# Transformer prologue on one core: both embeds, then both projections, then both units' row maxima

## What was changed

Before, every engine's order was embed 0, norm 0, projection 0, embed 1, norm 1, the row maxima of units 0 and 1, projection 1. After, it is embed 0, embed 1, norm 0, projection 0, projection 1, maxima. Batch 1's input goes to `x2`, not to `hx`, so that both inputs are there at once, and the store of h 1 waits for that of h 0. The scaling of norm 0 moves from GpSimd to VectorE. Batch 1's norm is done inside projection 0: VectorE takes the statistics after part s = 0 and the variance after s = 1, ScalarE computes the root after s = 2, and VectorE ends the root and scales after s = 3. The embed and the norm get semaphores of their own. From batch 2 on the order is that of before. On SyncE's list, too, the loads of `qa` and `ka` for the first units now stand behind the stores of projection 1.

```diff
--- before.py
+++ after.py
@@ -353,12 +353,14 @@
 
 
         qk = [f"{a}{s}" for s in range(4) for a in ("c", "e", "r")]
-        f_pe = Steps(sem("front_pe"), ["et0", "et1", "h0", "h1", "h2", "h3", "x0", "x1", "x2", "x3"] + qk
+        e_pe, e_act = (Steps(sem(f"embed_{n}"), ["et0", "et1", "h0", "h1", "h2", "h3"]) for n in ("pe", "act"))
+        f_pe = Steps(sem("front_pe"), ["x0", "x1", "x2", "x3"] + qk
                      + [f"v{k}" for k in range(4)])
-        f_act = Steps(sem("front_act"), ["et0", "et1", "h0", "h1", "h2", "h3", "ln", "rs", "xh0", "xh1", "xh2", "xh3"]
+        f_act = Steps(sem("front_act"), ["xh0", "xh1", "xh2", "xh3"]
                       + [f"{a}{s}" for s in range(4) for a in ("hc", "mc", "he", "me")] + [f"v{k}" for k in range(4)])
         norm_steps = [f"ag{t}" for t in range(TILES)] + ["var", "n1", "n2", "n3", "n4"]
-        f_dve = Steps(sem("front_dve"), [f"st{t}" for t in range(TILES)] + norm_steps + ["xl0", "xl1", "xl2", "xl3"]
+        n_dve, n_act = Steps(sem("input_norm"), [f"st{t}" for t in range(TILES)] + norm_steps), Steps(sem("input_root"), ["ln", "rs"])
+        f_dve = Steps(sem("front_dve"), ["xl0", "xl1", "xl2", "xl3"]
                       + [f"{a}{s}" for s in range(4) for a in ("rc", "t1", "t2", "qe", "re")])
         f_norm, b_norm = (Steps(sem(f"{n}_normed"), [f"xn{t}" for t in range(TILES)]) for n in ("front", "back"))
         f_pool = Steps(sem("front_pool"), [f"{a}{s}" for s in range(4) for a in ("lc", "le")])
@@ -395,6 +397,9 @@
 
         block = ctx.enter_context(nc.Block())
 
+        def input_of(b):
+            return x2 if isinstance(b, int) and b == 1 else hx
+
         def norm_beside(b, q, left):
 
 
@@ -402,7 +407,7 @@
             if q < 2 and not at_first(b):
                 return b_dve, b_act, b - 1, h, x2
             if q >= 2 and left >= UB + UB - q:
-                return f_dve, f_act, b + 2, hx, hx
+                return n_dve, n_act, b + 2, hx, hx
             return None
 
         def in_order(eng, front1, norm, front2, maxima, attend, between, back):
@@ -411,12 +416,11 @@
 
 
             front1(0)
-            norm(f_dve, f_act, 0, hx, hx)
+            front1(1)
+            norm(n_dve, n_act, 0, hx, hx)
             front2(0)
-            front1(1)
-            norm(f_dve, f_act, 1, hx, hx)
+            front2(1)
             maxima()
-            front2(1)
 
             def batch(b, left):
                 for q in range(UB):
@@ -456,8 +460,10 @@
             rows = lambda name, b: keep[name].rearrange("(b t p) c -> b p t c", p=P, t=TILES)[b]
 
             def front1(b):
-                alone(sp, f_act.sem, f_act.by("h3", b), waited_sp)
-                sp.dma_start(rows("h", b), hx[:]).then_inc(h_stored.sem, 16)
+                alone(sp, e_act.sem, e_act.by("h3", b), waited_sp)
+                if isinstance(b, int) and b == 1:
+                    sp.wait_ge(h_stored.sem, h_stored.by(0))
+                sp.dma_start(rows("h", b), input_of(b)[:]).then_inc(h_stored.sem, 16)
 
             def front2(b):
                 for s in range(4):
@@ -539,7 +545,7 @@
         def _(pe):
             pe.wait_ge(first_loaded, 16 * 3)
             pe.wait_ge(const_made, 4)
-            for steps in (f_pe, m_pe, t_pe, a_st, a_pv, b_pe):
+            for steps in (e_pe, f_pe, m_pe, t_pe, a_st, a_pv, b_pe):
                 pe.sem_inc(steps.sem, steps.free)
 
             def embed_turn(b):
@@ -549,12 +555,12 @@
                 for half in range(2):
                     for x in range(4):
                         ins = pe.transpose(st[:, half, P * x:P * (x + 1)], emb[:, 4 * half + x, :], identf[:])
-                    ins.then_inc(f_pe.sem, 1)
+                    ins.then_inc(e_pe.sem, 1)
 
             def embed(b, old):
 
                 for k, bank in enumerate((2, 3, 0, 1)):
-                    pe.wait_ge(f_act.sem, f_act.by("et0" if k < 2 else "et1", b))
+                    pe.wait_ge(e_act.sem, e_act.by("et0" if k < 2 else "et1", b))
                     if old is not None:
                         pe.wait_ge(*((b_dve.sem, b_dve.by(f"p{bank_turn[k]}", old)) if bank_turn[k] % 2 else
                                      (b_act.sem, b_act.by(f"p{bank_turn[k]}", old))))
@@ -562,20 +568,22 @@
                         t = 2 * k + x
                         ins = pe.matmul(st[:, bank, C * x:C * (x + 1)], embT[:, P * t:P * (t + 1)], proj[:],
                                         start=True, stop=True)
-                    ins.then_inc(f_pe.sem, 1)
+                    ins.then_inc(e_pe.sem, 1)
 
             bank_turn = (0, 1, 2, 3)
 
             def front1(b):
                 if b:
-                    pe.wait_ge(f_act.sem, f_act.end(b - 1))
+                    pe.wait_ge(e_act.sem, e_act.end(b - 1))
                 embed_turn(b)
                 embed(b, None)
 
             def front2(b):
 
-                if isinstance(b, int) and b < 2:
-                    pe.wait_ge(f_act.sem, f_act.by("h3", b))
+                if at_first(b):
+                    pe.wait_ge(e_act.sem, e_act.by("h3", 1))
+                elif isinstance(b, int) and b == 1:
+                    pe.wait_ge(f_act.sem, f_act.end(0))
                 else:
                     pe.wait_ge(b_dve.sem, b_dve.by("a3", b - 2))
                 for n in range(4):
@@ -583,7 +591,7 @@
                     for x in range(4):
                         t = 4 * half + x
                         pe.wait_ge(f_norm.sem, f_norm.by(f"xn{t}", b))
-                        ins = pe.transpose(st[:, n, P * x:P * (x + 1)], hx[:, t, P * ct:P * (ct + 1)], identf[:])
+                        ins = pe.transpose(st[:, n, P * x:P * (x + 1)], input_of(b)[:, t, P * ct:P * (ct + 1)], identf[:])
                     ins.then_inc(f_pe.sem, 1)
                 readers = ("rc", "t1", "t2")
                 for s in range(4):
@@ -654,7 +662,7 @@
                 if q == 2:
 
                     if left >= UB + 2:
-                        pe.wait_ge(f_act.sem, f_act.by("h3", b + 2))
+                        pe.wait_ge(e_act.sem, e_act.by("h3", b + 2))
                     if not at_first(b):
                         pe.wait_ge(b_act.sem, b_act.end(b - 1))
                         pe.wait_ge(b_dve.sem, b_dve.end(b - 1))
@@ -744,7 +752,7 @@
                     for n, bank in enumerate((2, 3, 0, 1)):
                         half, ct = divmod(n, 2)
                         if new is not None and n >= 2:
-                            pe.wait_ge(f_act.sem, f_act.by(f"et{bank}", new))
+                            pe.wait_ge(e_act.sem, e_act.by(f"et{bank}", new))
                         for x in range(4):
                             ins = pe.transpose(st[:, bank, P * x:P * (x + 1)], x2[:, 4 * half + x, P * ct:P * (ct + 1)], identf[:])
                         ins.then_inc(b_pe.sem, 1)
@@ -752,7 +760,7 @@
                     embed(new, old)
                 if old is not None:
                     if new is not None:
-                        pe.wait_ge(f_act.sem, f_act.by("h0", new))
+                        pe.wait_ge(e_act.sem, e_act.by("h0", new))
                     pe.wait_ge(b_act.sem, b_act.by("p2", old))
                     pe.wait_ge(b_dve.sem, b_dve.by("p3", old))
                     for t in range(TILES):
@@ -768,21 +776,21 @@
         def _(act):
             a = nc.scalar.activation
             act.wait_ge(first_loaded, 16 * 3)
-            for steps in (f_act, a_exp, a_out, b_act):
+            for steps in (e_act, n_act, f_act, a_exp, a_out, b_act):
                 act.sem_inc(steps.sem, steps.free)
             act.wait_ge(const_loaded, 16 * 5)
             a(w_out_h[:], w_out, ACT.Copy).then_inc(w_out_high, 1)
 
             def embed_turn(b):
                 for k in range(2):
-                    act.wait_ge(f_pe.sem, f_pe.by(f"et{k}", b))
-                    a(embT[:, BANK * k:BANK * (k + 1)], st[:, k, :], ACT.Copy).then_inc(f_act.sem, 1)
+                    act.wait_ge(e_pe.sem, e_pe.by(f"et{k}", b))
+                    a(embT[:, BANK * k:BANK * (k + 1)], st[:, k, :], ACT.Copy).then_inc(e_act.sem, 1)
 
             def embed(b):
                 for k, bank in enumerate((2, 3, 0, 1)):
-                    act.wait_ge(f_pe.sem, f_pe.by(f"h{k}", b))
-                    a(hx[:, 2 * k:2 * k + 2, :].rearrange("p t c -> p (t c)"), st[:, bank, :], ACT.Identity,
-                      scale=scale[:, 0:1]).then_inc(f_act.sem, 1)
+                    act.wait_ge(e_pe.sem, e_pe.by(f"h{k}", b))
+                    a(input_of(b)[:, 2 * k:2 * k + 2, :].rearrange("p t c -> p (t c)"), st[:, bank, :], ACT.Identity,
+                      scale=scale[:, 0:1]).then_inc(e_act.sem, 1)
 
             def front1(b):
                 embed_turn(b)
@@ -805,6 +813,8 @@
                     a(parts[:, side, 1, 0, :], rot[:], ACT.Copy).then_inc(f_act.sem, 1)
                     act.wait_ge(f_dve.sem, f_dve.by(f"re{s}", b))
```

(53 more changed lines are left out.)

## What the kernel has to compute

```python
h = embed[hashed_ids] @ proj_w.T * scale                 # 8 x 1024 x 256
x = layernorm(h)
q = [q_c, rope(q_e)]; k = [k_c, rope(k_e)]; v            # x through Wq_down, Wk_down, Wv_down and the up weights
att = softmax(causal(q @ k.T / sqrt(16)))                # per head, 1024 x 1024
h = h + (att @ v) @ Wc
h = h + experts(layernorm(h))                            # top 2 of 8, and a shared expert
```

## The kernel as it stood

| what | value |
|---|---|
| median of 3 runs | 2401.57 us (2395.63 to 2402.03) |
| profiled execution, its own time | 2402.63 us |
| its span | 2400.9 us |
| TensorE, busy share of the span | 87% |
| VectorE | 61% |
| ScalarE | 44% |
| GpSimd | 34% |
| mean granted clock of TensorE | 0.931 |
| first exponential of the attention | 207.66 us |

### Profiler output for the unedited kernel

How to read it: one execution, slowest core, us unless ns; L and a number is a source line. 1 busy time by engine, 2 the same in 40 slices (tenths; PEclk the granted TensorE clock), 3 DMA queues, 4 the chain that set the end, 5 groups by cost and what they waited for, 6 DMA issues and landing times. The chain is left out here.

```text
span 2400.9 us, 34683 instructions
## 1 busy us (share of the span) xinstructions
PE 2080.1 (87%) x13253; PEld 1338.8 (56%) x13253; DVE 1466.6 (61%) x2777; ACT 1060.2 (44%) x1556; POOL 806.0 (34%) x1087
## 2 busy tenths in 40 slices
PE   4689998999998998999999999759986999999890
PEld 4435454454454454454454444338875888888780
DVE  3386877777777777777777775263223544544464
ACT  1305646646646646646646546511112333433110
POOL 2313233333333334234233213226770110000677
PEclk9759999999999999999999998969998999999995
DMA  3334424424424424525514521145764243322786
GB/s 108 88 63 104 104 64 113 123 65 112 125 67 107 131 62 111 133 56 119 137 57 111 110 69 49 57 152 168 245 198 160 97 140 118 120 99 86 233 259 200
DMA packets 185378, 283.19 MB, mean 118 GB/s; under 512 B 22940, under 2 KB 152604, under 8 KB 178972
## 3 DMA queue, kind: packets, MB, share of 16 engines
q1 hardware_dynamic: 170876, 245.30, 36.9%
q0 software_dynamic: 14336, 35.67, 5.0%
HBM read 145.79 MB, written 135.00 MB: 117 GB/s over the span
## 5 line engine op out<-in xcount | busy, mean ns | idle before, releaser
L1044 DVE TENSOR_REDUCE mx<-sm 128x1 f32<-128x512 f32 (+3 forms) x1216 | 741.1, 656 | 190.3 <-PE sm L623 179.8
L844 ACT ACTIVATE prob<-st 128x1024 f32<-128x1024 f32 (+3 forms) x768 | 593.8, 810 | 328.3 <-PE st L669 321.7
L623 PE MATMUL sm<-ka,qa 96*128 96x128 bf16 (+3 forms) x2304 | 452.9, 288 | 27.5 <-DMA ka<-qk_parts 16.8
L939 POOL TENSOR_SCALAR_AFFINE_SELECT prob<-prob 128x256 f32<-128x256 f32 x512 | 207.0, 407 | 658.1 <-ACT prob L844 653.4
L669 PE MATMUL st<-qa,ka 99*128 99x512 bf16 (+3 forms) x1536 | 390.8, 338 | 41.3 <-issue 17.4
L623 PEld LDWEIGHTS sm<-ka,qa 96*128 96x128 bf16 x2304 | 192.1, 101 | 333.7 <-DVE mx L1044 205.4
L684 PE MATMUL pv<-prob,v 128*32 128x512 f32 (+3 forms) x3072 | 333.6, 508 | 2.9 <-POOL prob L939 2.4
L669 PEld LDWEIGHTS st<-qa,ka 99*128 99x128 bf16 x1536 | 132.5, 100 | 204.0 <-ACT prob L844 68.7
L921 POOL TENSOR_TENSOR parts<-prob,parts 128x512 bf16<-128x512 f32 x64 | 74.4, 1163 | 311.0 <-ACT parts L803 218.4
L1502 POOL DMA_INDIRECT room<-expert_out,idx x128 | 127.7, 998 | 137.5 <-DMA expert_out<-eo 99.0
L1480 POOL DMA_INDIRECT queues<-row,idx x128 | 128.8, 1006 | 52.4 <-issue 32.5
(11 more groups left out here) (215 smaller groups left out, 3582.0 us busy)
## 6 DMA issues: line engine op xcount, KB each, us to landing
qk_parts<-parts SPq DMA_DIRECT2D x64, 384.0 KB, 3.3
ka<-qk_parts SPq DMA_DIRECT2D x192, 128.0 KB, 7.9
queues<-zero SPq DMA_DIRECT2D x32, 640.0 KB, 3.4
xg<-queues SPq DMA_DIRECT2D x40, 512.0 KB, 4.3
expert_out<-eo SPq DMA_DIRECT2D x40, 512.0 KB, 2.9
qa<-qk_parts SPq DMA_DIRECT2D x32, 384.0 KB, 4.8
h_rows<-hx SPq DMA_DIRECT2D x8, 1024.0 KB, 4.4
qa<-qk_parts SPq DMA_DIRECT2D x32, 256.0 KB, 5.8
```

What stands on the lines that cost most here:

```text
L623: ins = pe.matmul(sm[:, max_bank(k), w * x:w * (x + 1)], qa[0:AUG, slot, hh, P * i:P * (i + 1)], ka[0:AUG, slot, hh, k0:k0 + w], start=par ...
L844: a(prob[:, n % 4, :, off:BANK], st[:, 2 * p:2 * p + 2, off:BANK], ACT.Exp).then_inc(a_exp.sem, 1)
L939: nc.gpsimd.affine_select(out=at, in_=at, compare_op=ALU.is_ge, fill=0.0, base=0, pattern=[[0, 2], [1, P]], channel_multiplier=-1).then_in ...
L1044: nc.vector.tensor_reduce(mx[:, heads[0]:heads[-1] + 1, i, part], sm[:, max_bank(k), 0:w * len(heads)].rearrange("p (h k) -> p h k", k=w), ...
```

## Timing with the edit

Faster: a run takes 0.65% less time than it did.

The kernel became faster: 2385.5 us median against 2401.8 us (12 runs of each), a ratio of 0.9935 with a 95% interval from 0.9923 to 0.9946.

A forecast was written before the change was run, and what follows sets the result against it. The prologue was taken as a chain of waits with no engine full, the longest TensorE's 16.8 us for ka. Terms -7.5 +1.5 +5 +0 +3 gave about +2 us, in the noise: 2402 us predicted, range 2394 to 2412.

The forecast's parts named there:

- the change acts in the prologue alone: Only the first 208 us of 2401 change; later work keeps its order, so prologue gains or losses reach the end one for one.
- sum for the prologue: Prologue terms -7.5 +1.5 +5 +0 +3, about +2 us, in the noise of 2402 us: no change.
- the delay of norm 0: Batch 0's norm, ahead of projection 0, starts some 9 us later because the second embed now stands ahead of it.
- the clock at the start of the attention: Attention follows maxima at clock 0.50, bounding it on TensorE: +2 to +5 us; 10 or more if 0.50 lasts.
- The second embed off the way to the loads: The embed at 103.4 to 110.9 us no longer stands between projection 0 and the ka loads: 7.5 us less.
- Norm 0: Ahead of projection 0: start some 9 us later, but scaling about 2.5 us on VectorE against 9.64 on GpSimd; net +1 to +2.
- Norm 1 inside projection 0: Batch 1's norm, before free under the DMA wait, now lies in or behind projection 0: +5 us.
- The wait for ka: Stays, now behind projection 1, with the parts' last store ahead but no 1 MB store of h: -2 to +2 us.

## Review

### Why the prediction was wrong

The main cause of the gain is that two scalings of 8 tiles moved from GpSimd (9.6 us each) to VectorE (2.67 us each), at two places where everything waits for them: ahead of projection 0, and behind the last batch's attention. (A third, norm 1's, moved too; in the old order it lay beside TensorE's wait for ka, which was 16.8 us with it on GpSimd and 16.4 us with it on VectorE.) With the old order and only the three scalings moved, the kernel took 2383.8 us against 2399.2 us before (ratio 0.9936); the whole change has a ratio of 0.9935. With the new order and the scalings of norm 0 and of the last norm left on GpSimd it took 2396.7 us (0.9986, interval 0.9975 to 0.9997).

Two things in the prediction failed. It held that the change acts in the prologue alone, which missed 6.6 us at the last batch; and its sum for the prologue was +2 us where -7.4 us were measured, mostly by two terms, the delay of norm 0 (3.3 us off) and the clock at the start of the attention (4.8 us off).

- **Where the change acts.** The prediction held that the change acts in the prologue alone and that behind it the order of the work stays. That step failed, and it is worth 6.6 us in the traces: the function `norm` on VectorE serves the prologue and the last batch, so its new last line scales the last batch as well. From the end of the root to the last logits it is 18.6 us before and 12.0 us after. With only this moved in the old order the kernel took 2390.4 us against 2399.2 us. The row for it was in the trace before, 9.63 us of GpSimd at 1552 us with TensorE, ScalarE and VectorE idle beside it.
- **The second embed off the way to the loads: -7.5 us.** Right. It stood between projection 0 and the loads from 103.4 to 110.9 us and no longer does; what it costs at its new place is in the next term.
- **Norm 0: +1.5 us forecast, -1.8 us measured** (first part of projection 0 at 76.31 us before, 74.50 after). The scaling was well sized (2.5 us against 2.67). The delay was not: the last step of the root came 4.8 us later (67.13 against 62.34 us), not some 9. The second embed ended 7.1 us behind the end of the first (63.45 against 56.37 us before), as ScalarE's share of it took 5.1 us (58.35 to 63.45), not the 6.8 us of before (104.09 to 110.88); and the statistics of norm 0, 2.71 us behind the embed before, were now done beside the second embed, so that from the end of the embeds to that last step it is 3.7 us, not 6.0. From there to the first part it is 7.4 us, not 14.0.
- **Norm 1 inside projection 0: +5 us forecast, +5.6 us measured.** Right. Projection 0 takes 30.5 us, not 27.0 (from its first part to the last v). The step from there to the first part of projection 1 takes 6.0 us, where before, from the end of the maxima, it took 3.9.
- **The wait for ka: 0 (-2 to +2) forecast, -1.3 us measured**, from the end of what releases the loads to the first maximum (16.7 us before, 15.4 after). Right. Projection 1 itself was 0.8 us shorter; the maxima kept their length, 49.1 and 49.4 us.
- **The clock at the start of the attention: +3 us forecast, -1.8 us measured for this step.** Wrong. The maxima do run at 0.50 for the most part, but the attention does not stay there:

```profile
190.00:200.00 10.00, 10.00 (x30) 3.16 (x30) 9.68 (x17) 0.00 (x0) 0.00 (x0) 0.50 0.62 109
200.00:210.00 10.00, 9.72 (x85) 4.82 (x84) 7.88 (x15) 5.66 (x9) 3.99 (x9) 0.97 0.01 2
```

  In this view of the changed kernel the granted clock is the third number from the end: 0.50 in the last stretch of the maxima, 0.97 in the stretch that begins 1.1 us ahead of the first exponential. So after maxima at 0.50 the clock was up within these ten microseconds. Before, the same ten microseconds, which held the end of projection 1 and the first 2.3 us of the attention, had 0.89:

```profile
200.00:210.00 10.00, 7.51 (x51) 5.97 (x52) 5.25 (x9) 5.83 (x9) 3.28 (x6) 0.89 0.55 171
```

  There TensorE ended projection 1 before the other engines and idled 2.3 us ahead of the first scores; the two microseconds from 207.6 on had a clock of 0.53, and ScalarE idled 0.89 us ahead of the first exponential. Now the first scores were ready when the last maximum ended (201.22 us), 1.0 us less for this step, and unit 0 took 29.1 us at a clock of 1.00, not 29.9 at 0.94. The four other kernels, each with a part of the change alone, agree: 29.1 us at 1.00 twice with the new order, 29.9 at 0.94 and 30.9 at 0.91 with the old. So the slower start was that of the kernel before. The transfers beside unit 0 fell too (the DMA share from 0.51 to 0.13), and no run parts the two.
- **The sum.** For the prologue +2 us was forecast and -7.4 us measured; the terms are -7.5 -1.8 +5.6 -0.8 -1.3 +0.3 -1.0 -0.8, by rounding -7.3. With the last batch's 6.6 us that makes 14.0 of the 16.3 us. The remaining 2.3 us are not settled. The interval of the time includes 14.0. Where the last scaling stays on GpSimd, from its start to the logits it took 18.5 us in the kernel before and 21.3 us in both kernels with the new order, by the clock that TensorE was granted, so that moving it can be worth more than 6.6 us. And the traces lie 19.5 us apart: from the first exponential of unit 1 to the end of the last root it took 1314.6, 1311.7 and 1312.6 us in the three kernels with the old order, and 1308.6, 1310.0 and 1306.7 in the three with the new. That may be an effect of the order that the prediction did not have, or chance, with one trace of each kernel; behind the last logits the same kernels spread from 829.5 to 837.2 us in code that none of the edits touches.
- **What the order is worth.** The forecast that the order saves the embed and pays it back with norm 1 was right. The order's own part is 3.4 us by the ratio (0.7 to 6.0), 2.5 us by the medians, 1.5 us by its trace at unit 1, and beside VectorE's scalings no part of it can be measured (0.9935 with it, 0.9936 without).

### What to carry to other kernels

A line added to a helper acts at every call: list the callers on each engine, and read the row of each in the trace, before saying where a change acts. An elementwise step on a slow engine costs its full difference only where all engines wait for it; here that was so at the two ends of a pipeline, while the same scaling on GpSimd in the steady state lies beside the attention (no run here moved that one, so what it costs there is not shown). And when a change bundles an order with a choice of engine, run each alone: the larger part of the diff, the new order, gave the smaller part of the time.

### What the runs showed of the hardware

- The same scaling (128 x 256 float32 in SBUF, two scalars per partition) took 1.20 us a tile on GpSimd (9.64 us for 8) and 0.33 us on VectorE (2.67 us for 8), so 3.6 times as long on GpSimd. The Trainium skill, GPSIMD Engine Reference, section 4.1 Engine selection, calls GpSimd about 2 times slower for operations with two inputs and roughly at line rate with one input; for this operation, which reads one tile and two columns of scalars, the traces show the larger gap.
- Inside projection 0 of the changed kernel the eight scalings of norm 1 took 3.54 us on VectorE, not 2.67: the first of them lasted 1.28 us and the others 0.40. It began at 103.26 us, and a subtraction of GpSimd ran from 103.22 to 104.39 us. The cause is not isolated.
- While GpSimd scaled the last batch TensorE did nothing and the view gives its clock as 0.50 to 0.53; the same 48 matmuls behind it then ran at 0.50 in two kernels and at 0.69 in the kernel before, 2.8 us apart. In the changed kernel, with VectorE's scaling, the 5.5 us from 1538.5 us on had 0.50, and the seven ahead of the logits, with most of these matmuls, had 0.74:

```profile
1544.00:1551.00 7.00, 5.84 (x38) 5.37 (x37) 1.21 (x3) 0.60 (x1) 0.00 (x0) 0.74 0.57 214
```

  The Trainium skill, TensorE: Matmul & The Clock Gate, Part 1, says that the default state is the throttled one and that activity releases it; by that rule the first scores of the attention should bring the clock up by themselves, and there the trace agrees (0.50, then 0.97 within the ten microseconds of the first scores). Through the last maxima ahead of them it stood at 0.50, though the view has TensorE busy for all of those ten microseconds.
